# A transformer layer with routed experts on one core: a bias added with the experts' biases, identity products in two waits of TensorE, another order and other banks ahead of the experts, scatters that wait in pairs

## The chip, the cores and the metric

The kernel runs on one core of a Trainium2 chip. The time is device microseconds from the first to the last instruction and what lies around them, median of three runs. A core has TensorE (PE, matmuls into eight PSUM banks), VectorE (DVE), ScalarE (ACT), GpSimd (POOL) and SyncE (SP), which work side by side and wait for each other on semaphores; PE, ACT and DVE share the banks, and DMA queues are fed from SP and POOL here.

## What is computed

```python
x = L0_attn_src                                   # (8, 1024, 128) float32
xn = _layernorm(x)
x = x + attn_layer(xn) + experts(xn)

# attn_layer: attn_out = linear_attention(layer_norm(src, g1, be1))
#   (16 heads of 8, elu + 1 features, kv summed over all rows of a batch)
#   x = src + attn_out
#   h = gelu(layer_norm(x, g2, be2) @ w1 + b1)
#   return x + h @ w2 + b2                        # 128 -> 512 -> 128
# experts: gate = xf @ gate_w; weights, sel = top_k(gate, 2); softmax
#   8 experts, 128 -> 2*256 -> swiglu -> 128, with dense_1_b and dense_2_b
#   out = sum over the two chosen experts of y * weight
```

`softmax` over the two chosen gates makes the two weights of a row sum to one.

## The kernel before

**Stages.** Eight batches b of 1024 rows, each in two halves h of 512. First all batches are normalised, transposed and gated. Then `pe_step(b)` and its partners `act_step(b)` and `dve_step(b)` run, as a pipeline written out by hand: the feed-forward part of batch b (`ff_up` with `w1`, `gelus`, `ff_down` with `w2`), the attention of batch b+1 (`kv_acc`, `attend`, `divide`, `trans_y`, `out_proj`, `second_norm`, `trans_b`) and the projections of batch b+2 (`project_q`, `project_kv`). They run for b = -1 to 4, then come the experts, and then b = 5, 6, 7 (`MID` is 5, `LAST` is 7, `QN` is 14). Each engine's order is the order of the code.

**Experts.** The rows of `xn` are sorted by expert through memory: POOL issues 128 indirect DMAs (`scatter_rows`, 128 rows each, 64 for the first choice and 64 for the second) that write `expert_rows`. When all have landed (semaphores `list_dma`), SP loads tiles of 256 rows (`load_rows`, into `xg`), and 71 tiles (`NM`) go through `rows_up` (transposes), `high_x` on ACT and `low_x` on DVE (a float32 value is split in two float32r parts), `expert_up` (two halves g and v), `swish` on ACT, `limit` and `gate_up` on DVE, `expert_down`, and `out_rows` on ACT; POOL scatters the results to `expert_out` (L468). After the experts SP loads those rows back and DVE adds them (`add_y`, L1078 and L1081), batch by batch, between its other work, and last of all `add_ff(LAST, 0)` and `add_ff(LAST, 1)` (L1001), each followed by the last stores.

**Places that the change and the prediction touch.** `ff_down` (L1337, L1342) opens its bank with a product of ones and `bias_2` (three rows of bf16 that sum to the float32 bias `b2`), and adds 16 products of `hh` and `w2`, which the trace shows as two passes each. `bv_rows` (L631) is a copy of the value bias for `mask_kv`; it stands on ACT behind the four `elu` groups of batch 0. `split_rows_high` and `split_rows_low` on DVE split the experts' bias rows `er_raw` (24 rows of 256 + 128) in three bf16 parts. `scatter_rows` (L437) waits, from its fifth call on, for the call four before it:

```python
free_wait(pool, list_dma[n % 4], 16 * (n // 4))
```

Ahead of the experts `rows_up(0)` waits for `kf_ready` and writes bank 0, `rows_up(1)` bank 1; the first row tiles `xg` are in a place of their own. `split` is true in the step b = 4 alone.

Of the kernel before, what the change touches and what calls it, by code (L numbers as in the profile page):

```python
# [6 lines left out]
P = 128  # L7
# [24 lines left out]
def layer_kernel(nc, x, wqkv, wo, w1, w2, wgate, vecs, ew1, ew2g, erow, out):  # L32
# [37 lines left out]
    with ExitStack() as ctx:  # L70
# [28 lines left out]
        bias_2 = sb("bias_2", [P, GT, D], BF16)  # L99
# [101 lines left out]
        list_dma = [s(f"list_dma_{q}") for q in range(4)]  # L201
# [36 lines left out]

        def list_count(q, n):

            return 16 * ((n - q + 3) // 4)
# [4 lines left out]
        def _(sp):  # L246
# [44 lines left out]
            def load_rows(n, j):  # L291
                u = n % RX
                if n == 0:
                    sp.wait_ge(s("pad_dma"), 16 * (NE + 1))
                    for q in range(4):
                        sp.wait_ge(list_dma[q], list_count(q, LISTS))
# [71 lines left out]
        def _(pool):  # L368
# [66 lines left out]
            def scatter_rows(n, src, index):  # L435
                free_wait(pool, list_dma[n % 4], 16 * (n // 4))
                g.indirect_dma_start(xs, bass.IndirectOffsetOnAxis(ap=index, axis=0), src, None)\  # L437
                    .then_inc(list_dma[n % 4], 16)

            for k in range(2):  # L440
                if k == 1:
# [3 lines left out]
                    for q in range(4):  # L445
                        pool.wait_ge(list_dma[q], list_count(q, NT))
# [27 lines left out]
        def _(act):  # L474
# [35 lines left out]
            def bias_rows():  # L510
                act.wait_ge(s("parts_done"), 1)
                act.wait_ge(s("c_bias"), 4)
                for dst, c, n in ((bias_k, 0, 2), (bias_v, 1, 1), (bias_o, 2, GT), (bias_2, 3, GT)):
# [67 lines left out]
            def act_step(b, ff, att, proj, more, split):  # L581
# [56 lines left out]
            def high_x(n):  # L638
                act.wait_ge(s("xt_done"), n + 1)
                free_wait(act, s("v_done"), n - RT + 1)  # L640
                a.activation(xT_p[:, n % RT, 0, :], banks[:, n % 2, 0:MT], ACT.Copy).then_inc(s("xT_ready"), 1)
# [40 lines left out]
        def _(dve):  # L682
# [92 lines left out]
            def split_rows_high():  # L775
                dve.wait_ge(s("er_in"), 48)
                v.tensor_scalar(er_raw[0:n3, 0:FE], er_raw[0:n3, 0:FE], 1.0, None, ALU.add).then_inc(s("er_step"), 1)
                dve.wait_ge(s("er_step"), 1)
                v.tensor_copy(er_part[0:n3, 0, :], er_raw[0:n3, :]).then_inc(s("er_step"), 1)
                dve.wait_ge(s("er_step"), 2)  # L780
# [3 lines left out]
            def split_rows_low():  # L784
                dve.wait_ge(s("er_step"), 3)
                v.tensor_copy(er_part[0:n3, 1, :], er_rest[0:n3, :]).then_inc(s("er_step"), 1)
                dve.wait_ge(s("er_step"), 4)
                v.tensor_tensor(er_rows[0:n3, :], er_rest[0:n3, :], er_part[0:n3, 1, :], ALU.subtract)\
                    .then_inc(s("er_step"), 1)
                dve.wait_ge(s("er_step"), 5)  # L790
                v.tensor_copy(er_rows[0:2 * NE, :], er_part[0:2 * NE, 1, :]).then_inc(s("er_step"), 1)
                dve.wait_ge(s("er_step"), 6)
# [294 lines left out]
            def dve_step(b, ff, att, proj, more, split):  # L1087
# [28 lines left out]
                if split:  # L1116
                    for n in range(PRE):
                        low_w(n)
# [30 lines left out]
            def low_x(n):  # L1149
                dve.wait_ge(s("xT_ready"), n + 1)  # L1150
                free_wait(dve, s("v_done"), n - RT + 1)
                v.tensor_tensor(xT_p[:, n % RT, 1, :], banks[:, n % 2, 0:MT], xT_p[:, n % RT, 0, :], ALU.subtract)\  # L1152
# [15 lines left out]
            for n in range(2):  # L1168
                low_x(n)
            for h in range(2):  # L1170
# [12 lines left out]
        def _(pe):  # L1183
# [114 lines left out]

            def trans_b(b, h):
# [30 lines left out]
            def ff_down(b, h):  # L1330
# [3 lines left out]
                elif b != LAST:  # L1334
                    pe.wait_ge(s("res_done"), gi)
                bank = down_bank(b, h)
                mm(banks[:, bank, :], ones_b[:, 0:P], bias_2[:, :, :].rearrange("p c n -> p (c n)"),  # L1337
                   start=True, stop=False)
                for f in range(NF):
                    pe.wait_ge(s("gelu_done"), gi * NF + f + 1)  # L1340
                    for t in range(GT):
                        last = mm(banks[:, bank, t * D:(t + 1) * D], hh[:, f, t * P:(t + 1) * P], w2_s[:, f, :],  # L1342
                                  start=False, stop=(f == NF - 1 and t == GT - 1))
                last.then_inc(s("w2_done"), 1)

            def pe_step(b, ff, att, proj):
# [31 lines left out]
                if proj:  # L1378
# [3 lines left out]
                    project_kv(b + 2, 1, (0,))  # L1382
                if att:
# [36 lines left out]
            project_q(0, 1)  # L1420
            pe.wait_ge(s("slots_ready"), 1)
            project_kv(0, 0)
            project_kv(0, 1)
            pe.wait_ge(s("gates_ready"), NBATCH)
            mm(banks[:, 6, 0:D], ones_b[:, 0:P], bias_v[:, 0, :], start=True, stop=True).then_inc(s("bv_done"), 1)
            rank(1, 7)
# [104 lines left out]
```

## Time and profile before

| | |
|---|---|
| median of 3 runs | 514.07 us (512.91 to 514.75) |
| the profiled execution | 514.62 us, its span 512.2 us |
| mean granted clock of TensorE | 0.979 |
| PE, DVE, ACT, POOL busy | 465.1, 398.1, 333.6, 333.9 us |
| scatters of rows (POOL) | 128, from 49.15 us on |
| experts on PE | from 221.06 us to about 438.5 us |

Rows of the trace give the start in us from the span's beginning, then the duration. In a merged row (x6) the duration is from the first start to the last end. A duration has some latency in it, so that starts can lie closer together than one duration. Brackets at the end say how long the engine had been idle before and what it waited for; "issue" is idle time with nothing seen that it waited for.

### The profile page before, as it was taken

How to read it: one execution, taken by the hardware profiler on the slowest of the kernel's cores; microseconds unless marked ns; L12 is line 12 of the kernel's file. 1: busy time of each engine (PE TensorE's matmuls, PEld its weight loads, DVE VectorE, ACT ScalarE, POOL GpSimd, SP SyncE). 2: the span in 40 equal slices, each digit the busy share in tenths (PEclk: the TensorE clock that was granted, in tenths of full speed). 3: DMA queues.
4: the chain of work that ended last, by engine and by line, in shares of the span. 5: the costliest groups of instructions: out<-in, count | busy, mean ns of one | idle time of the engine just before them, and what ended most of it. 6: DMA issues, size and time to landing. Idle time of an engine off the chain costs nothing. (4 is left out here: it accounts for less than half of the span.)

```text
span 512.2 us, 11765 instructions
## 1 busy us (share of the span) xinstructions
PE 465.1 (91%) x3592; PEld 425.8 (83%) x3592; DVE 398.1 (78%) x1009; ACT 333.6 (65%) x761; POOL 333.9 (65%) x329
## 2 busy tenths in 40 slices
PE   2689579899899999969999999999999999999985
PEld 2588468778788888959999999999998999887964
DVE  6989687886969886787777777878777777367997
ACT  2587948595756565667767776777777777447232
POOL 8698777777777777707787777877786778500000
PEclk9999799999999999979999999999999999999989
DMA  7500111111141121536768676868687775195234
GB/s 243 161 3 6 49 54 57 51 55 53 44 137 54 52 73 55 157 90 183 233 198 249 191 244 196 254 187 248 206 243 214 206 223 152 30 374 214 84 123 164
DMA packets 47191, 74.42 MB, mean 145 GB/s; under 512 B 9197, under 2 KB 29561, under 8 KB 47130
## 3 DMA queue, kind: packets, MB, share of 16 engines
q1 hardware_dynamic: 38490, 56.62, 36.3%
q0 software_dynamic: 8640, 17.06, 9.7%
q8 instruction: 29, 0.48, 0.4%
q14 instruction: 32, 0.26, 0.2%
HBM read 51.17 MB, written 23.39 MB: 146 GB/s over the span
## 5 line engine op out<-in xcount | busy, mean ns | idle before, releaser
L437 POOL DMA_INDIRECT expert_rows<-xn_rows,slot_u x128 | 127.4, 995 | 40.8 <-issue 38.7
L1474 PE MATMUL banks<-w_ring,hs 128*128 128x128 f32 x568 | 82.9, 282 | 0.5 <-DVE hs L1165 0.5
L1134 DVE TENSOR_TENSOR w_split<-ew_ring,w_split 128x512 fp32r<-128x512 f32 x71 | 49.2, 694 | 40.3 <-ACT w_split L617 40.2
L1474 PEld LDWEIGHTS banks<-w_ring,hs 128*128 128x128 f32 x568 | 75.4, 193 | 1.6 <-DVE hs L1165 0.7
L468 POOL DMA_INDIRECT expert_out<-bb,xg_first x48 | 55.7, 1160 | 31.9 <-ACT bb L658 14.7
L1460 PE MATMUL banks<-xT_p,w_split 128*128 128x256 f32 x426 | 71.6, 297 | 0.0
L1450 PE MATMUL banks<-xT_p,w_split 128*128 128x256 f32 x426 | 69.2, 299 | 2.2 <-DVE xT_p L1152 2.1
L468 POOL DMA_INDIRECT expert_out<-bb,ek x48 | 56.4, 1176 | 16.6 <-issue 12.5
L1326 PE MATMUL banks<-bT_p,w_p 128*128 128x512 f32 x192 | 54.9, 420 | 9.4 <-ACT hh L578 3.2
L468 POOL DMA_INDIRECT expert_out<-bb,x x46 | 52.8, 1147 | 14.1 <-issue 11.6
L1460 PEld LDWEIGHTS banks<-xT_p,w_split 128*128 128x128 f32 x426 | 61.7, 194 | 0.0
L647 ACT ACTIVATE ysb<-banks,w_ring 128x256 f32<-128x256 f32 x142 | 60.0, 484 | 2.3 <-PE banks L1450 2.2
L1342 PEld LDWEIGHTS banks<-w_s,hh 128*128 128x128 f32 x512 | 59.8, 192 | 0.7
L1342 PE MATMUL banks<-w_s,hh 128*128 128x128 f32 x512 | 59.7, 275 | 0.0
L1450 PEld LDWEIGHTS banks<-xT_p,w_split 128*128 128x128 f32 x426 | 56.2, 193 | 3.7 <-issue 2.7
L578 ACT ACTIVATE hh<-banks,cols 128x512 f32<-128x512 f32 x64 | 42.9, 687 | 18.0 <-PE banks L1326 17.2
L1165 DVE SCALAR_TENSOR_TENSOR hs<-ysb,vm 128x512 f32<-128x512 f32 x71 | 49.2, 693 | 6.5
L1326 PEld LDWEIGHTS banks<-bT_p,w_p 128*128 128x128 f32 x192 | 33.8, 192 | 22.0 <-issue 7.1
L1158 DVE TENSOR_SCALAR vm<-banks 128x512 f32<-128x512 f32 x71 | 48.3, 681 | 3.3 <-PE banks L1462 3.2
L617 ACT ACTIVATE w_split<-ew_ring 128x512 fp32r<-128x512 f32 x71 | 44.8, 630 | 7.3 <-DMA ew_ring<-in_ew 7.1
L1462 PE MATMUL banks<-ones_b,br_ring 128*128 128x256 bf16 x142 | 40.5, 285 | 0.0
L1476 PE MATMUL banks<-br_ring,ones_b 128*128 128x128 bf16 x142 | 31.1, 219 | 0.0
(216 smaller groups left out, 919.3 us busy)
## 6 DMA issues: line engine op xcount, KB each, us to landing
ew_ring<-in_ew SPq DMA_DIRECT2D x71, 256.0 KB
w_ring<-in_ew2g SPq DMA_DIRECT2D x71, 129.0 KB
x_all<-in_src SPq DMA_DIRECT2D x8, 512.0 KB, 4.4
aT_all<-expert_out SPq DMA_DIRECT2D x8, 512.0 KB, 8.3
xn_rows<-expert_out SPq DMA_DIRECT2D x8, 512.0 KB, 9.0
out<-x_all SPq DMA_DIRECT2D x7, 512.0 KB, 2.6
xg_first<-expert_rows SPq DMA_DIRECT2D x24, 132.0 KB
ek<-expert_rows SPq DMA_DIRECT2D x24, 132.0 KB
```

The source lines that it names most:

```text
L437: g.indirect_dma_start(xs, bass.IndirectOffsetOnAxis(ap=index, axis=0), src, None)\
L468: g.indirect_dma_start(ye, bass.IndirectOffsetOnAxis(ap=xg[n % RX][:, t, D:D + 1].bitcast(U32), axis=0), yo[:, n % RY, t, :], None, bounds ...
L617: a.activation(w1_split[:, n % RS, 0, :], ew_ring[:, u, :], ACT.Copy).then_inc(s("w1_high"), 1)
L647: last = a.activation(sg[:, n % 2, f * MT:(f + 1) * MT], banks[:, 2 + n % 2, f * MT:(f + 1) * MT], ACT.Gelu_apprx_sigmoid, bias=w2_ring[:, ...
L1134: v.tensor_tensor(w1_split[:, n % RS, 1, :], ew_ring[:, n % RW, :], w1_split[:, n % RS, 0, :], ALU.subtract).then_inc(s("w1_low"), 1)
L1158: v.tensor_scalar(vm[:, n % 2, :], banks[:, 4 + n % 2, :], 1.0 + LIMIT, 1.0 - LIMIT, ALU.min, ALU.max)\
L1165: v.scalar_tensor_tensor(hs[:, n % 2, :], sg[:, n % 2, :], GATED_LIMIT, vm[:, n % 2, :], ALU.min, ALU.mult).then_inc(s("hs_ready"), 1)
L1326: last = mm(banks[:, UP_BANKS[h][f], :], w1_p[:, w_, f * P:(f + 1) * P], bT_p[:, h, x_, :], start=(i == 0), stop=(i == 2))
L1342: last = mm(banks[:, bank, t * D:(t + 1) * D], hh[:, f, t * P:(t + 1) * P], w2_s[:, f, :], start=False, stop=(f == NF - 1 and t == GT - 1))
L1450: last = mm(banks[:, 2 + n % 2, f * MT:(f + 1) * MT], w1_split[:, n % RS, w_, f * P:(f + 1) * P], xT_p[:, n % RT, x_, :], start=(i == 0), ...
L1460: mm(banks[:, 4 + n % 2, f * MT:(f + 1) * MT], w1_split[:, n % RS, w_, FE + f * P:FE + (f + 1) * P], xT_p[:, n % RT, x_, :], start=(i == 0 ...
L1474: mm(banks[:, 6 + n % 2, t * D:(t + 1) * D], hs[:, n % 2, c * MT + t * P:c * MT + (t + 1) * P], w2_ring[:, u, c * D:(c + 1) * D], start=(c ...
```

## The change

- **Bias.** The product L1337 is gone from `ff_down` (16 calls), and the first real product opens the bank. `b2` is now added once to the second-layer biases of all experts (on 24 rows, in `split_rows_high`); since the two weights of a row sum to one, every row receives it once. For that PE makes one more small product at the start (next to that of `bias_v`), ACT one more copy, `b2_rows`, and DVE one more addition. `bias_2` shrinks from 512 to 128 columns.
- **Identity products.** `stay_warm` multiplies the identity with itself, 16 times ahead of `kv_acc(0)` and 10 times ahead of `trans_b(0, 0)`. The result is not used. Both wait for `bv_saved`, which is now early, since the copy of `bv_rows` has moved ahead of `elu_k(0, 0)`.
- **Order and banks ahead of the experts.** `rows_up(0)` and `rows_up(1)` write banks 4 and 5; they wait for `qf_ready` and `res_done`. On ACT the copies of batch 5 (`evac_b`) stand behind `high_x(0)` and `high_x(1)`, and the table load for the experts behind them; on DVE `split_b` and `add_x1` of batch 5 stand behind `low_x(0)` and `low_x(1)`.
- **Scatters.** `list_dma` has two semaphores instead of four, and only each second scatter waits, for the pair before the last.

```diff
@@ scatters
-                free_wait(pool, list_dma[n % 4], 16 * (n // 4))
+                if n % 2 == 0:
+                    free_wait(pool, list_dma[n // 2 % 2], 32 * (n // 4))
                 g.indirect_dma_start(xs, bass.IndirectOffsetOnAxis(ap=index, axis=0), src, None)\
-                    .then_inc(list_dma[n % 4], 16)
+                    .then_inc(list_dma[n // 2 % 2], 16)
@@ act_step
-                if att:
+                if att and not split:
                     evac_b(b + 1, 0)
                 if proj:
                     elu_k(b + 2, 1)
-                if att and b + 1 != LAST:
+                if att and b + 1 != LAST and not split:
                     evac_b(b + 1, 1)
@@ ACT, start
             elu_q(0, 0)
+            act.wait_ge(s("bv_done"), 1)
+            a.activation(b2_rows[:, :], banks[:, 6, D:2 * D], ACT.Copy).then_inc(s("b2_saved"), 1)
+            a.activation(bv_rows[:, :], banks[:, 6, 0:D], ACT.Copy).then_inc(s("bv_saved"), 1)
             elu_k(0, 0)
             elu_q(0, 1)
             elu_k(0, 1)
-            act.wait_ge(s("bv_done"), 1)
-            a.activation(bv_rows[:, :], banks[:, 6, 0:D], ACT.Copy).then_inc(s("bv_saved"), 1)
@@ ACT, ahead of the experts
-            a.activation(warm[:, 1:2], cols[:, 0:1], ACT.Gelu_apprx_sigmoid)
             for n in range(2):
                 high_x(n)
+            for h in range(2):
+                evac_b(MID, h)
+            a.activation(warm[:, 1:2], cols[:, 0:1], ACT.Gelu_apprx_sigmoid)
@@ split_rows_high
+                dve.wait_ge(s("b2_saved"), 1)
+                v.tensor_tensor(er_raw[0:n3, FE:FE + D], er_raw[0:n3, FE:FE + D], b2_rows[0:n3, :], ALU.add)\
+                    .then_inc(s("er_biased"), 1)
@@ DVE, ahead of the experts
             for n in range(2):
                 low_x(n)
+            for h in range(2):
+                split_b(MID, h)
+            add_x1(MID)
@@ PE
+            def stay_warm(place, n):
+                for _ in range(n):
+                    mm(place, ident[:, :], ident[:, :], start=True, stop=True)
@@ ff_down
-                mm(banks[:, bank, :], ones_b[:, 0:P], bias_2[:, :, :].rearrange("p c n -> p (c n)"),
-                   start=True, stop=False)
@@ pe_step
+                if b == -1:
+                    pe.wait_ge(s("bv_saved"), 1)
+                    stay_warm(banks[:, 6, 0:D], 10)
                 if att:
                     trans_b(b + 1, 0)
@@ PE, start
             rank(1, 7)
+            pe.wait_ge(s("bv_saved"), 1)
+            stay_warm(banks[:, 6, 0:D], 16)
             kv_acc(0)
@@ rows_up
-                if n == 0:
-                    pe.wait_ge(s("kf_ready"), QN - 1)
+                if n < 2:
+                    pe.wait_ge(s("qf_ready"), QN - 1 + n)
+                if n == 1:
+                    pe.wait_ge(s("res_done"), 2 * MID)
```

The order on ACT between the last projections of the first stage and the first expert tile, before (`eq` and `ek` are the features of batch 6, `bT_p` the copy of batch 5 for its feed-forward part, `xT_p` that of the first two expert tiles, `ysb` the output of `swish`):

```order
L547 ACTIVATE eq<-eq 128x512 [waits qe1]
L571 ACTIVATE bT_p<-banks 128x512 [waits w1_done,bt_done]
L557 ACTIVATE ek<-banks 128x512 [waits kf_ready,kv_done]
L559 ACTIVATE vv<-banks 128x4x128 [waits kvacc_done]
L561 ACTIVATE ek<-ek 128x512 [waits ke1]
L571 ACTIVATE bT_p<-banks 128x512 [waits w1_done,bt_done]
L662 ACT_TABLE_LOAD
L662 ACTIVATE warm<-cols 128x1
L641 ACTIVATE xT_p<-banks 128x256 [waits xt_done] x2
L531 ACTIVATE aT_p<-aT_all 128x512 [waits kv_done,aT_ready] x2
L647 ACTIVATE ysb<-banks,w_ring 128x256 [waits g_done]
```

and of the change:

```order
L553 ACTIVATE eq<-eq 128x512 [waits qe1]
L563 ACTIVATE ek<-banks 128x512 [waits kf_ready,kv_done]
L565 ACTIVATE vv<-banks 128x4x128 [waits kvacc_done]
L567 ACTIVATE ek<-ek 128x512 [waits ke1]
L648 ACTIVATE xT_p<-banks 128x256 [waits xt_done] x2
L577 ACTIVATE bT_p<-banks 128x512 [waits w1_done,bt_done] x2
L673 ACT_TABLE_LOAD
L673 ACTIVATE warm<-cols 128x1
L537 ACTIVATE aT_p<-aT_all 128x512 [waits kv_done,aT_ready] x2
L654 ACTIVATE ysb<-banks,w_ring 128x256 [waits g_done]
```

The copies `xT_p` have moved up, ahead of both `bT_p` and of the table load; everything that they passed now lies between them and `ysb`.

On DVE at the same place, before (`w_split` is `low_w`, `vm` is `limit`, `hs` is `gate_up`):

```order
L1134 TENSOR_TENSOR w_split<-ew_ring,w_split 128x512 [waits w1_high] x2
L823 SCALAR_TENSOR_TENSOR qf<-banks,cols,eq 128x512 [waits y_mm_done,qe_ready] x2
L1063 TENSOR_TENSOR bT_p<-banks,bT_p 128x512 [waits w1_done,bT_ready]
L832 SCALAR_TENSOR_TENSOR kf<-banks,ek 128x512 [waits kvacc_done,v_ready,ke_ready] x2
L1063 TENSOR_TENSOR bT_p<-banks,bT_p 128x512 [waits w1_done,bT_ready]
L1068 TENSOR_TENSOR x_all<-x_all,x 128x1024
L1152 TENSOR_TENSOR xT_p<-banks,xT_p 128x256 [waits xT_ready] x2
L816 TENSOR_TENSOR aT_p<-aT_all,aT_p 128x512 [waits kv_done,aTh_ready] x2
L1158 TENSOR_SCALAR vm<-banks 128x512 [waits v_done]
L1165 SCALAR_TENSOR_TENSOR hs<-ysb,vm 128x512 [waits vm_ready,sg_ready]
```

and of the change:

```order
L836 SCALAR_TENSOR_TENSOR qf<-banks,cols,eq 128x512 [waits y_mm_done,qe_ready]
L1152 TENSOR_TENSOR w_split<-ew_ring,w_split 128x512 [waits w1_high]
L836 SCALAR_TENSOR_TENSOR qf<-banks,cols,eq 128x512 [waits y_mm_done,qe_ready]
L1152 TENSOR_TENSOR w_split<-ew_ring,w_split 128x512 [waits w1_high]
L845 SCALAR_TENSOR_TENSOR kf<-banks,ek 128x512 [waits kvacc_done,v_ready,ke_ready] x2
L1170 TENSOR_TENSOR xT_p<-banks,xT_p 128x256 [waits xT_ready] x2
L1076 TENSOR_TENSOR bT_p<-banks,bT_p 128x512 [waits w1_done,bT_ready] x2
L1081 TENSOR_TENSOR x_all<-x_all,x 128x1024
L829 TENSOR_TENSOR aT_p<-aT_all,aT_p 128x512 [waits kv_done,aTh_ready] x2
L1176 TENSOR_SCALAR vm<-banks 128x512 [waits v_done]
```

Here too `xT_p` has moved ahead of the work for batch 5 (`bT_p` and `x_all`), which now follows it.

## Rows read from the trace of the kernel before

**Rows 1.** Scatters L437 by source, the whole stretch; then one of them alone

```profile
L437 POOL DMA_INDIRECT expert_rows<-xn_rows,slot_u x128: 954/964/1576, 49.2 to 216.3; - x128
DMA to landing us min/median/max: 2.3/2.3/4.1
...
DMA to landing us min/median/max: 3.6/3.6/3.6
```

**Rows 2.** POOL in order of time, first two scatters and the last

```profile
49.15 1.38 POOL L437 DMA_INDIRECT expert_rows<-xn_rows,slot_u  x1 [2.09 <-issue]
50.84 1.26 POOL L437 DMA_INDIRECT expert_rows<-xn_rows,slot_u  x1 [0.30 <-issue]
...
216.25 0.97 POOL L437 DMA_INDIRECT expert_rows<-xn_rows,slot_u  x1 [0.30 <-issue]
```

**Rows 3.** SP's queue in order of time, behind the scatters

```profile
218.86 1.36 SPq L305 DMA_DIRECT2D xg_first<-expert_rows  x3
```

**Rows 4.** PE in order of time, ahead of the experts and into them

```profile
216.10 0.60 PE L1306 MATMUL banks<-ident,bb 128*128 128x128 f32 x4
...
217.36 0.60 PE L1306 MATMUL banks<-ident,bb 128*128 128x128 f32 x4
221.06 1.26 PE L1437 MATMUL banks<-ident,xg_first 128*128 128x128 f32 x4 [3.11 <-DMA xg_first<-expert_rows]
223.54 1.62 PE L1450 MATMUL banks<-xT_p,w_split 128*128 128x256 f32 x6 [1.22 <-DVE xT_p L1152]
...
229.26 0.61 PE L1474 MATMUL banks<-w_ring,hs 128*128 128x128 f32 x4
```

**Rows 5.** ACT in order of time, early, and ahead of the experts

```profile
26.91 2.03 ACT L483 ACTIVATE x<-x_all,nbias,rr 128x128 f32<-128x128 f32 x5 [1.35 <-DVE nbias L723]
...
220.12 1.28 ACT L662 ACT_TABLE_LOAD   x1
...
222.35 0.38 ACT L641 ACTIVATE xT_p<-banks 128x256 fp32r<-128x256 f32 x1 [0.43 <-PE banks L1437]
222.64 1.14 ACT L531 ACTIVATE aT_p<-aT_all 128x512 fp32r<-128x512 f32 x2
```

**Rows 6.** DVE in order of time, ahead of the experts

```profile
221.73 1.22 DVE L1068 TENSOR_TENSOR x_all<-x_all,x 128x1024 f32<-128x1024 f32 x1
222.86 0.75 DVE L1152 TENSOR_TENSOR xT_p<-banks,xT_p 128x256 fp32r<-128x256 f32 x2
...
227.75 0.69 DVE L1165 SCALAR_TENSOR_TENSOR hs<-ysb,vm 128x512 f32<-128x512 f32 x1
```

**Rows 7.** Windows: busy of PE, PEld, DVE, ACT, POOL, PE's granted clock, DMA

```profile
221.20:228.10 6.90, 5.55 (x25) 4.73 (x25) 4.65 (x9) 3.87 (x10) 0.00 (x0) 0.51 0.41 114
```

**Rows 8.** PE in order of time, one `ff_down` of 16

```profile
198.31 0.38 PE L1337 MATMUL banks<-bias,ones_b 128*128 128x512 bf16 x1
198.53 3.73 PE L1342 MATMUL banks<-w_s,hh 128*128 128x128 f32 x32
```

**Rows 9.** PE in order of time, behind two early waits, and a later `kv_acc`

```profile
56.44 3.81 PE L1271 MATMUL banks<-vv,kf 128*128 128x129 f32 x16 [4.37 <-DVE kf L832]
...
75.08 1.11 PE L1306 MATMUL banks<-ident,bb 128*128 128x128 f32 x4 [2.93 <-DVE bb L1033]
...
77.51 0.83 PE L1306 MATMUL banks<-ident,bb 128*128 128x128 f32 x4
...
193.04 2.05 PE L1271 MATMUL banks<-vv,kf 128*128 128x129 f32 x16
```

**Rows 10.** The end: DVE, PE and DVE in order of time

```profile
487.15 0.69 DVE L1001 TENSOR_TENSOR x_all<-x_all,banks 128x512 f32<-128x512 f32 x1 [0.19 <-PE banks L1342]
...
494.12 0.52 PE L1337 MATMUL banks<-bias,ones_b 128*128 128x512 bf16 x1
494.48 3.73 PE L1342 MATMUL banks<-w_s,hh 128*128 128x128 f32 x32
...
499.32 0.69 DVE L1063 TENSOR_TENSOR bT_p<-banks,bT_p 128x512 fp32r<-128x512 f32 x1 [0.35 <-ACT bT_p L571]
```

More of the change, by code:

```diff
@@ L98, in layer_kernel @@
         bias_o = sb("bias_o", [P, GT, D], BF16)
-        bias_2 = sb("bias_2", [P, GT, D], BF16)
+        bias_2 = sb("bias_2", [P, 1, D], BF16)
+        b2_rows = sb("b2_rows", [P, D])
         bv_rows = sb("bv_rows", [P, D])
@@ L200, in layer_kernel @@
         ring_in = [s(f"ring_in_{u}") for u in range(RW)]
-        list_dma = [s(f"list_dma_{q}") for q in range(4)]
+        list_dma = [s(f"list_dma_{q}") for q in range(2)]
         back_dma = [s(f"back_dma_{q}") for q in range(4)]
@@ L237, in down_bank, with rows_bank @@
             return 4 if (b, h) == (LAST, 1) else 5
+        def rows_bank(n):
+            return 4 + n if n < 2 else n % 2
         def list_count(q, n):
-            return 16 * ((n - q + 3) // 4)
+            return 16 * (n // 4 * 2 + min(max(n % 4 - 2 * q, 0), 2))
         block = ctx.enter_context(nc.Block())
@@ L294, in load_rows @@
                     sp.wait_ge(s("pad_dma"), 16 * (NE + 1))
-                    for q in range(4):
+                    for q in range(2):
                         sp.wait_ge(list_dma[q], list_count(q, LISTS))
@@ L444, in _ @@
                     g.memset(br_ring[:, :, :], 0.0).then_inc(s("c_ring"), 1)
-                    for q in range(4):
+                    for q in range(2):
                         pool.wait_ge(list_dma[q], list_count(q, NT))
@@ L512, in bias_rows @@
                 act.wait_ge(s("c_bias"), 4)
-                for dst, c, n in ((bias_k, 0, 2), (bias_v, 1, 1), (bias_o, 2, GT), (bias_2, 3, GT)):
+                for dst, c, n in ((bias_k, 0, 2), (bias_v, 1, 1), (bias_o, 2, GT), (bias_2, 3, 1)):
                     a.activation(dst[0:3, :, :], banks[0:3, 6, c * D:(c + 1) * D].rearrange("p (a d) -> p a d", a=1)
@@ L1116, in dve_step @@
                 if split:
-                    for n in range(PRE):
-                        low_w(n)
+                    for h in range(2):
+                        feature_q(b + 2, h)
+                        low_w(h)
+                    for h in range(2):
+                        feature_k(b + 2, h)
+                    return
                 if proj:
@@ L1169, in _ @@
                 low_x(n)
+            for h in range(2):
+                split_b(MID, h)
+            add_x1(MID)
             for h in range(2):
@@ L1342, in ff_down @@
                         last = mm(banks[:, bank, t * D:(t + 1) * D], hh[:, f, t * P:(t + 1) * P], w2_s[:, f, :],
-                                  start=False, stop=(f == NF - 1 and t == GT - 1))
+                                  start=(f == 0 and t == 0), stop=(f == NF - 1 and t == GT - 1))
                 last.then_inc(s("w2_done"), 1)
@@ L1420, in _ @@
             project_q(0, 1)
+            pe.wait_ge(s("gates_ready"), NBATCH)
+            mm(banks[:, 6, 0:D], ones_b[:, 0:P], bias_v[:, 0, :], start=True, stop=True)
+            mm(banks[:, 6, D:2 * D], ones_b[:, 0:P], bias_2[:, 0, :], start=True, stop=True).then_inc(s("bv_done"), 1)
             pe.wait_ge(s("slots_ready"), 1)
```

26 lines of the change are left out of this document (10 added, 16 removed).

## The prediction

> **What bounds the kernel now.** I read the page first: PE is busy for nine tenths of the span, so products taken from it look like time gained. That holds only where PE is what the others wait for, so I went through the stages in order of time, engine by engine, and asked at each border what is waited for last.
>
> The border that decides is the one ahead of the experts. POOL's rows show one unbroken stream of 128 scatters: the first starts at 49.15, the last at 216.25, so one each (216.25 - 49.15) / 127 = 1.316 us, of which about 0.97 is the instruction and 0.30 the gap behind the one before [rows 1, 2]. SP may load the first sorted rows only when the last scatter has landed, 2.3 us after its start, at about 218.55; its load goes out at 218.86 [rows 1, 3]; PE gets the rows at 221.06 after 3.11 us of idle time [rows 4]. PE, ACT and DVE had their own work done at about 218 to 223, so scatters and engines arrive nearly together. The start of the experts is tied to the scatters, whatever PE saves before.
>
> Behind that border PE is busy nearly without gaps for 71 tiles. At the end DVE takes over: it adds the experts' rows and waits for PE only 0.19 us at 487.15 and 0.35 us at 499.32 [rows 10], and then works without a gap until the last stores.
>
> The sum is made against the profiled execution, 514.62 us (span 512.2); the median is 514.07, 0.55 less, and I carry the difference over to it.
>
> **The change part by part.**
>
> *The bias products.* One costs PE not its 0.38 us but the distance to the next start, 0.22 us [rows 8]. Ten of the 16 stand ahead of the experts: 10 x 0.22 = 2.2 us earlier for PE. Of the six at the end, the two of batch 5 stand where PE leads and the others follow: 0.44 us. The two of batch 6 lie beside DVE's chain of additions and the norm of the last batch; of them only DVE's wait of 0.19 us can go. The product at 494.12 (0.36 us to the next start) delays the copy for which DVE waits 0.35 us at 499.32: that wait goes, 0.35. The last one ends before DVE gets there: nothing. Sum of the end: 0.44 + 0.19 + 0.35 = 0.98 us [rows 8, 10]. Bounds: 0.5, if DVE finds another wait in each place, and 1.4, if the batch 6 products count too.
>
> *What the bias costs elsewhere.* One product, one small copy on ACT, one addition on 24 rows on DVE, all ahead of the experts and covered by the slack that the next paragraph works out. The shorter copy of `bias_2` lies before a wait of ACT for DVE of 1.35 us [rows 5] and gives nothing.
>
> *Identity products.* A float32 product of this size is two passes; 32 passes took 3.73 us [rows 8], so 16 products are 3.7 us and 10 are 2.3 us. They go into waits of 4.37 and 2.93 us [rows 9], so they fit with 0.6 us to spare in each. Behind the first wait `kv_acc` took 3.81 us, a later one 2.05 [rows 9]: the granted clock was at its lower level of 1.2 GHz. Behind the second wait the two `trans_b` start 2.43 us apart, later 1.26 [rows 4, 9]. If the clock stays at 2.4 GHz, that is 1.76 + 1.17 = 2.9 us earlier for PE and all that hangs on it. With the bias: 2.9 + 2.2 = 5.1 us. PE would then be ready for the experts near 213 instead of 218, and wait for the scatters. None of the 5.1 reaches the end. Without that cover (an earlier end of the scatters) it would be worth up to 5.1.
>
> The Trainium skill (TensorE: Matmul & The Clock Gate, HAM oscillation) says that TensorE falls to half its clock when it idles between bursts, and the trace agrees with the 3.81 against 2.05 us. By that rule alone the identity products are a gain; the row on the scatters says where it ends.
>
> *Does the stream of scatters start or run otherwise?* Its start hangs on DVE's ranking work, which no edit touches. The second scatter had no wait to make (waits begin with the fifth) and yet stands 0.30 us behind the end of the first, as the last one does [rows 2]. So the gap is not the wait, and dropping each second wait gives nothing. What the pairs can do is harm: a scatter with an even number now waits also for the one three before it, which started 3 x 1.27 = 3.8 us earlier. Less the 0.30 gap, a landing later than about 3.5 us holds POOL. The median is 2.3 and the longest 4.1 [rows 1]; of the 64 landings that are recorded, I found three above 3.5, the shortest 3.6 [rows 1]. Cost: 0 at least, (3.6 - 3.5) + (4.1 - 3.5) = 0.7 at most for what is recorded, if they fall alike. I take 0.25 us, nearer to zero since late landings lie beside SP's big loads, which move.
>
> *The new order ahead of the experts.* Before, the rows come at 221.06 and `expert_up(0)` starts at 223.54, since DVE is first busy with `add_x1` until 222.86 [rows 4, 6]. Now ACT and DVE have nothing else to do when the rows come: half of the four transposes is done at about 221.6, the first copy of ACT takes 0.38 and ends at about 221.95, DVE's `low_x(0)` at 222.35, and PE can start at 222.4: 1.1 us earlier. But the work that was passed now stands ahead of `swish(0)` and `gate_up(0)`. ACT: second copy until 222.7 [rows 5], two `bT_p` (1.1), table load 1.28, a copy of one column (0.1), two `aT_p` (1.14): 226.3 [rows 5]; `swish(0)` ends at 227.0. DVE: two `split_b` at 0.6 apart until 224.5, `add_x1` 1.22, two `split_a` behind ACT's until 227.0, `limit` and `gate_up` 0.69 each with 0.1 between: `hs` is ready at 228.5 [rows 6, 10]. Before it was ready at 227.75 + 0.69 = 228.4 [rows 6]. So `expert_down(0)`, which started at 229.26 [rows 4], can start at 228.5, 0.75 us earlier, if PE is there by then. PE worked at the lower clock until 228.1 [rows 7]; if that moment does not move, `expert_up(1)` ends at 228.8 and the gain is 0.45. I take 0.65. Bounds: 0, if ACT's longer chain makes itself felt, and 1.1, the whole lead of `expert_up(0)`.
>
> *Sum:* -0.98 - 0.65 + 0.25 = -1.4 us, from 514.6 to 513.2 for the profiled execution, 512.7 for the median.
>
> **The rivals.**
>
> *The early gain reaches the end.* If the scatters ended sooner, PE's 5.1 us would come on top: 514.1 - 1.4 - 5.1 = 507.6. It needs the 0.30 gap to shrink for each second scatter, by 5.1 / 64 = 0.08 us or more. Against it: the gap is there without a wait. Chance 0.06.
>
> *The pairs slow the stream (the other side).* Each four scatters now take 1.27 + 0.30 + L or 5.06 us, whichever is longer, L being the landing; so each 0.1 us of L above 3.5 costs 32 x 0.1 = 3.2 us. It decides from an L of 3.6 us in the middle of the distribution: -1.4 + 3.2 = +1.8, 515.9. For it: landings of 3.6 to 4.1 exist. Against it: the median is 2.3, as low as the minimum. Chance 0.08.
>
> *The stream changes by chance.* 128 scatters at the usual 0.96 us would be 122.9 us, the mean of 0.995 makes it 4.5 us more; single ones take up to 1.58 [rows 1]. If the engines' new timing makes that a fifth to a third more or less, the experts start 0.9 to 1.5 us later or earlier: 511.5 or 514.0. The Trainium skill (SBUF — State Buffer, two separate sides) says that VectorE can keep GpSimd from writing descriptors while it holds their shared port, by which a moved VectorE could lengthen or shorten single scatters; no row here shows that as the cause. Chance 0.16, half to each side.
>
> *The longer chain on ACT and DVE takes the lead back.* If `hs` of the first tile comes 1 us later than worked out, the order is worth less than nothing: -0.98 + 0.25 + 0.3 = -0.4, 513.6. For it: ACT's chain has 4.6 us of work in a row where it had 1.5 before. Chance 0.10.
>
> *The sum as worked out.* Chance 0.60.
>
> **How the numbers follow.** About 0.3%, 1.54 us here, is what a measurement of this kernel can tell from no change; the forecast of -1.4 lies just inside. The bounds of the terms give -2.5 (end 1.4, head 1.1, pairs 0) to +0.2 (0.5, 0, 0.7), 511.6 to 514.3; the 0.60 falls to 0.29 faster and 0.31 same. Faster: 0.29 + 0.06 + 0.08 = 0.43. Same: 0.31 + 0.08 + 0.10 + 0.01 = 0.50. Slower: 0.07. The range leaves out the first rival and most of the second, and widens a little for the third: 511.3 to 514.5.
>
> **What would show each step right or wrong.** In the changed profile: the first scatter at 49.15 and the last near 216.3 to 217; gaps of 0.30 on both kinds of scatters; PE's clock full from 50 to about 215; the last `trans_b` of the first stage near 213, then some 8 us of idle time ended by the DMA of `xg_first`; `expert_up(0)` 1.3 us behind the start of the first `rows_up` (2.5 before) and `expert_down(0)` 7.4 us behind it (8.2 before); at the end no wait of DVE at the last `bT_p`. The prediction is wrong if the last scatter starts more than 1.5 us away from 216.25, in either direction, or if the two waits of DVE at the end stay.

## The result, and the profile after

The change takes 518.4 us (median of 5 runs, 517.79 to 520.7) against 514.07 before, also the median of 5: ratio 1.0096, 95% interval 1.0068 to 1.0123. By the medians it is 4.3 us slower where I forecast 1.4 us faster, outside my range. The profiled execution took 520.7 us and is the slowest of the five, so its rows show 2.3 us more than the median; its span is 519.0, 6.8 us longer than before. Its page begins:

```profile
span 519.0 us, 11846 instructions
## 1 busy us (share of the span) xinstructions
PE 463.9 (89%) x3620; PEld 426.9 (82%) x3629; DVE 396.9 (76%) x1010; ACT 332.8 (64%) x762; POOL 334.2 (64%) x329
...
PEclk9999999999999999858999999999999999999998
```

All engines are as busy as before, within 1.3 us. So the loss is in waits, and the rows that follow put it ahead of the experts. The scatters, grouped by source (as [rows 1]), with what the engine waited for:

```profile
L443 POOL DMA_INDIRECT expert_rows<-xn_rows,slot_u x128: 953/964/1788, 49.2 to 224.0; - x128
its engine sat idle before it (us, times) until:
  issue: 42.0, 121
  DMA expert_rows<-xn_rows,slot_u: 3.9, 6
...
DMA to landing us min/median/max: 2.3/2.3/4.2
```

The first starts where it did, the last at 224.03 instead of 216.25 [rows 2]: 7.8 us of the stream's length, more than the whole loss. Of the 7.8 us 2.1 are longer instructions (the scatters were busy for 129.5 us, not 127.4), and the rest are gaps. POOL in order of time shows the two kinds of gaps:

```profile
99.33 0.96 POOL L443 DMA_INDIRECT expert_rows<-xn_rows,slot_u  x1 [0.30 <-issue]
100.61 0.96 POOL L443 DMA_INDIRECT expert_rows<-xn_rows,slot_u  x1 [0.31 <-issue]
101.87 0.95 POOL L443 DMA_INDIRECT expert_rows<-xn_rows,slot_u  x1 [0.30 <-issue]
104.31 0.95 POOL L443 DMA_INDIRECT expert_rows<-xn_rows,slot_u  x1 [1.49 <-DMA expert_rows<-xn_rows,slot_u]
...
201.85 0.97 POOL L443 DMA_INDIRECT expert_rows<-xn_rows,slot_u  x1 [0.30 <-issue]
206.23 0.98 POOL L443 DMA_INDIRECT expert_rows<-xn_rows,slot_u  x1 [3.41 <-issue]
```

The first four rows are the mechanism of my second rival: the scatter at 104.31 has an even number (40) and waits for the one three before it, from 99.33, whose landing took 4.2 us. Four such waits (scatters 14, 26, 40, 56) add 0.73, 0.14, 1.19 and 0.29 us to the usual 0.30. Together they are 2.3 us. The gap of 3.41 is larger than all four, 3.1 us above the usual, and is another matter: scatter 113 (counted from 0, as all here) has no wait in the code.

The rest of the profile, PE and SP in order of time (as [rows 3, 4, 9]):

```profile
51.93 3.74 PE L1323 MATMUL banks<-ident 128*128 128x128 f32 x32
...
70.79 2.40 PE L1323 MATMUL banks<-ident 128*128 128x128 f32 x20
...
212.51 0.60 PE L1332 MATMUL banks<-ident,bb 128*128 128x128 f32 x4
228.76 1.20 PE L1469 MATMUL banks<-ident,xg_first 128*128 128x128 f32 x4 [15.64 <-DMA xg_first<-expert_rows]
230.58 1.62 PE L1482 MATMUL banks<-xT_p,w_split 128*128 128x256 f32 x6 [0.63 <-DVE xT_p L1170]
...
236.85 0.61 PE L1502 MATMUL banks<-w_ring,hs 128*128 128x128 f32 x4
...
446.30 0.66 PE L1502 MATMUL banks<-w_ring,hs 128*128 128x128 f32 x4
```

```profile
226.57 1.36 SPq L310 DMA_DIRECT2D xg_first<-expert_rows  x3
```

PE's last `trans_b` of the front starts at 212.51 instead of 217.36 [rows 4], 4.85 us earlier, and PE then waits 15.64 us. From 446.30, the last product of the second layer of the last expert tile, to the end are 72.7 us; the same row of before stands at 438.00, 74.2 us ahead of its end.

At the end of the profile DVE no longer waits at the two places that I named [rows 10]; `add_ff`, as an example:

```profile
494.39 0.68 DVE L1014 TENSOR_TENSOR x_all<-x_all,banks 128x512 f32<-128x512 f32 x1
```

### The profile page after: what moved, and what is told of

It is laid out like the page before. It is cut to its first block and busy times, and to the rows that moved or that the text cites. A ratio compares the mean times of both kernels' runs of the same rounds, so it can differ in the third digit from the quotient of the medians.

```text
span 519.0 us, 11846 instructions
## 1 busy us (share of the span) xinstructions
PE 463.9 (89%) x3620; PEld 426.9 (82%) x3629; DVE 396.9 (76%) x1010; ACT 332.8 (64%) x762; POOL 334.2 (64%) x329
## 5 line engine op out<-in xcount | busy, mean ns | idle before, releaser
L443 POOL DMA_INDIRECT expert_rows<-xn_rows,slot_u x128 | 129.5, 1011 | 46.3 <-issue 42.0
L474 POOL DMA_INDIRECT expert_out<-bb,xg_first x48 | 54.3, 1132 | 30.4 <-ACT bb L665 14.5
L1352 PE MATMUL banks<-bT_p,w_p 128*128 128x512 f32 x192 | 53.8, 413 | 10.5 <-ACT hh L584 3.4
L1170 DVE TENSOR_TENSOR xT_p<-banks,xT_p 128x256 fp32r<-128x256 f32 x71 | 29.7, 418 | 14.1 <-ACT xT_p L648 14.0
```

The lines of the kernel that those rows point to most:

```text
L474: g.indirect_dma_start(ye, bass.IndirectOffsetOnAxis(ap=xg[n % RX][:, t, D:D + 1].bitcast(U32), axis=0), yo[:, n % RY, t, :], None, bounds ...
L1352: last = mm(banks[:, UP_BANKS[h][f], :], w1_p[:, w_, f * P:(f + 1) * P], bT_p[:, h, x_, :], start=(i == 0), stop=(i == 2))
```

## The experiments

### The scatters' waits

First the waits alone, in both directions. `a_old_waits`, the change with the old waits:

```diff
-                if n % 2 == 0:
-                    free_wait(pool, list_dma[n // 2 % 2], 32 * (n // 4))
+                free_wait(pool, list_dma[n % 4], 16 * (n // 4))
```

> The changed kernel with the scatters' old waits (four semaphores, each scatter waits for the one four before it), all else as changed. Theory 'pairs': the pair wait holds POOL behind late landings, so the gaps above 0.33 us in the stream go, the last scatter starts near 218 (busy time as in the changed kernel, gaps 0.30) or earlier, and the time falls from 518.4 to 512.5 to 515. Rival 'timing': the stream is longer because engines and SP's weight loads lie elsewhere beside it, whatever the waits: long gaps stay, last scatter at 221 to 224, time 517 to 519.

Measured: 514.34 us (12 runs), ratio to before 1.0013 (0.9995 to 1.0030). Last scatter at 219.38, between my two numbers. One long gap stayed, of 1.14 us: scatter 120 waits for 116, which had started at 204.27 and of which the last landing event stands at 209.93, 5.7 us later. So even four scatters back can hold POOL.

```profile
210.19 1.00 POOL L442 DMA_INDIRECT expert_rows<-xn_rows,slot_u  x1 [1.14 <-DMA expert_rows<-xn_rows,slot_u]
```

`b_pair_waits` has the reverse edit, in the kernel before.

> The kernel before with the pair waits alone. Theory 'pairs': gaps of 0.4 to 3.4 us appear in the stream of scatters, the last one starts 3 to 8 us later than 216.25, time 517 to 521. Rival 'timing': the stream stays as it was, gaps of 0.30 throughout, time 513.5 to 514.5.

Measured: 516.27 us against 513.65, ratio 1.0073 (1.0044 to 1.0102), last scatter at 218.91. Time and last scatter lie just below the ranges that I gave, but the loss is clear. POOL in order of time, late in the stream:

```profile
199.77 0.97 POOL L438 DMA_INDIRECT expert_rows<-xn_rows,slot_u  x1 [1.87 <-issue]
...
209.35 0.97 POOL L438 DMA_INDIRECT expert_rows<-xn_rows,slot_u  x1 [0.72 <-DMA expert_rows<-xn_rows,slot_u]
...
212.08 0.97 POOL L438 DMA_INDIRECT expert_rows<-xn_rows,slot_u  x1 [0.49 <-DMA expert_rows<-xn_rows,slot_u]
```

`a_wide_waits`, the change with pairs that wait for the pair four back:

```diff
-                    free_wait(pool, list_dma[n // 2 % 2], 32 * (n // 4))
+                    free_wait(pool, list_dma[n // 2 % 4], 32 * (n // 8))
```

> The changed kernel with pairs over four semaphores: each second scatter waits for the pair four back, so a scatter started 7 or 8 scatters earlier (about 9 us). No landing seen so far (at most 4.2 us) can hold it. Theory 'pairs': no gaps, last scatter near 218, time 512.5 to 514.5, the same as with the old waits or up to 1 us less. Rival 'timing': gaps and time as in the changed kernel, 517 to 519.

Measured: 514.21 us, 1.0007 (0.9991 to 1.0023). Every gap between scatters is 0.30 again; the last starts at 218.24.

`a_again` is the change once more:

> The changed kernel again, unchanged. If the gap of 3.41 us at 202.8 is a fixed part of it, it comes again at the same scatter, and the last scatter starts near 224. If it is a matter of one execution, this profile lacks it or has it elsewhere, and the last scatter starts near 220.6. Time 518.4 either way.

Measured: 519.37 us, 1.0117 (1.0076 to 1.0158). The gap at scatter 113 came again, with 1.53 us, and one of 1.41 at scatter 116, which waits for 113; the last scatter starts at 222.34.

```profile
203.32 0.97 POOL L443 DMA_INDIRECT expert_rows<-xn_rows,slot_u  x1 [1.53 <-issue]
```

So the pair waits cost 4 to 5 us in the change (518.4 to 519.4 against 514.2 to 514.3) and 2.6 in the kernel before. That is settled by both directions. What isn't: how much of it is the waits themselves. Above the usual 0.30 us the long gaps add up to 5.4, 2.9 and 2.3 us in the profiles of the change, of `a_again` and of `b_pair_waits`; 3.1, 1.2 and 1.6 of that stand at scatter 113. Its gap is in all three profiles of kernels with pair waits (3.41, 1.53, 1.87) and in none of the other kernels, which show 0.30 or 0.31 there, but that scatter has no wait. In the changed kernel it ends 0.23 us after scatter 112 has landed, but in `a_again` it ends at 203.32, before 112 has landed (last event at 203.72), so the landing of 112 isn't the cause. SP's eleven loads of weights lie around that gap in the changed kernel (199.60 to 205.38), but in `b_pair_waits` they begin at 204.13, behind it; so this block of loads isn't the cause either. No run tells what is.

### Why the change gains nothing without the pair waits

Without them the change is no faster than the kernel before, though its end is 1.5 us shorter. The place is again the stream. The scatters by source, for before, `a_wide_waits` and `w_bias_back` (below) were busy for 127.4, 129.6 and 128.5 us; for the second the row is

```profile
L443 POOL DMA_INDIRECT expert_rows<-xn_rows,slot_u x128 | 129.6, 1013 | 40.8 <-issue 38.6 <-DMA expert_rows<-xn_rows,slot_u 1.8 <-POOL xn_rows L455 0.3
```

I laid each scatter longer than 1.03 us beside VectorE's rows. Two places, POOL and DVE in order of time; first `a_wide_waits`:

```profile
192.60 1.22 DVE L1081 TENSOR_TENSOR x_all<-x_all,x 128x1024 f32<-128x1024 f32 x1
192.92 1.75 POOL L443 DMA_INDIRECT expert_rows<-xn_rows,slot_u  x1 [0.31 <-issue]
194.97 0.97 POOL L443 DMA_INDIRECT expert_rows<-xn_rows,slot_u  x1 [0.30 <-issue]
```

and the same place in the kernel before:

```profile
193.36 0.96 POOL L437 DMA_INDIRECT expert_rows<-xn_rows,slot_u  x1 [0.30 <-issue]
193.50 1.22 DVE L1068 TENSOR_TENSOR x_all<-x_all,x 128x1024 f32<-128x1024 f32 x1
194.63 0.97 POOL L437 DMA_INDIRECT expert_rows<-xn_rows,slot_u  x1 [0.30 <-issue]
```

The addition ends at 193.82 in the first, the scatter that began during it at 194.67, 0.85 later. In the second the scatter was there 0.14 us before the addition and is not lengthened, and the next comes when the addition has 0.09 us left. Of 16 long scatters of `a_wide_waits` 13 end 0.83 to 0.85 us behind an operation of VectorE that has all its inputs in SBUF (twelve with two inputs, one cast); the other three lie at VectorE's ranking work. None follows `bT_p` or `add_ff`, which read a bank. So a scatter that begins while such an operation runs does its work only after it. The fourteen profiles together say so too. Of the scatters that began at least 0.05 us into a TENSOR_TENSOR or SCALAR_TENSOR_TENSOR and at least 0.3 us ahead of its end, all 137 were held (lengthened by more than 0.06 us) where its inputs lay in SBUF, and one of 281 where one input was a bank. The scatters that end behind an SBUF operation make 4.6 us of extra length in `a_wide_waits` and 2.7 in the kernel before: 1.9 of the 2.2 us.

The Trainium skill (SBUF — State Buffer, Who interferes with whom) says the same: GpSimd and a VectorE operation with two SBUF inputs exclude each other for a whole instruction when GpSimd reads SBUF, and who issues first decides. For GpSimd these rows agree, with 0.84 us. For VectorE they don't: in the second row group the scatter was first, and the addition took its usual 1.22 us; in no profile did it take more than 1.28. The same section infers that `tensor_tensor` doesn't hold up GpSimd's writing of descriptors; the scatters here are DMAs issued by GpSimd, and they were held.

Four tests of that. `w_no_adds` takes the operation away:

```diff
+                if b <= MID:
+                    xs_ = xs_[:, 0:8]
-                v.tensor_tensor(xs_, xs_, x1[...], ALU.add)
+                v.tensor_tensor(xs_, xs_, x1[...][:, 0:xs_.shape[1]], ALU.add)
```

> The wide-wait kernel with all but 8 of 1024 columns of the addition x_all += x1 left out for batches 0 to 5 (the output lacks that sum). In the wide-wait kernel four scatters that began while this addition ran ended 0.83 to 0.85 us after it and were 2.04 us longer than 0.965 in total (0.09, 0.39, 0.77, 0.79). Theory 'VectorE holds POOL': those four go back to 0.96, so the scatters' busy time falls from 129.6 to about 127.6 us (other long ones may come or go with VectorE's earlier work, within 1 us) and the last scatter starts near 216.2, not 218.24. Rival 'something else makes single scatters long' (memory traffic, the table loads of ACT beside them): 129 to 130 us, last scatter near 218.

Measured, in a single run: busy 129.3 us, last scatter at 217.93, 514.31 us. By the sum the rival has it. But no scatter beside `x_all` is long any more; instead VectorE came earlier everywhere, and others fell into its operations:

```profile
173.87 2.06 POOL L443 DMA_INDIRECT expert_rows<-xn_rows,slot_u  x1 [0.30 <-issue]
```

with two `aT_p` (all SBUF) in a row from 173.81 to 175.09, 0.85 us before its end. So taking one operation out moves the phases of all behind it, and one such profile can't tell the theories apart.

`w_stt` changes the form of the instruction:

```diff
-                v.tensor_tensor(xs_, xs_, x1[...], ALU.add)
+                v.scalar_tensor_tensor(xs_, xs_, 1.0, x1[...], ALU.mult, ALU.add)
```

> The wide-wait kernel with x_all += x1 and the low half of the split of aT written as SCALAR_TENSOR_TENSOR (times 1.0) in place of TENSOR_TENSOR; same operands, all in SBUF, same result. Theory 'the form holds POOL': scatters beside these operations go back to 0.96; busy time falls from 129.6 to about 125.9 us, last scatter near 214.5, and the time to 514.2 - 3.7 = 510.5 if PE is ready (it is, at about 213 to 217). Rival 'two SBUF inputs hold POOL, whatever the form': busy time 128 to 131 us, time 513 to 515.

Measured: 514.23 us, 1.0004 (0.9984 to 1.0024); busy 130.7 us. The form makes no difference:

```profile
189.57 1.21 DVE L1081 SCALAR_TENSOR_TENSOR x_all<-x_all,x 128x1024 f32<-128x1024 f32 x1
189.88 1.74 POOL L443 DMA_INDIRECT expert_rows<-xn_rows,slot_u  x1 [0.30 <-issue]
```

The pair of runs that decides adds the same time on VectorE at the same four places, once with two SBUF inputs, once with one. `w_extra_two` and `w_extra_one`:

```diff
@@ add_x1, for b < 4
+                    v.tensor_tensor(aT_all[...], x1[...], x1[...], ALU.add)      # w_extra_two
+                    v.tensor_reduce(aT_all[...], x1[...], AX_X, ALU.add)         # w_extra_one
```

> The wide-wait kernel with four useless additions on VectorE, each 1.22 us over 128x1024 float32 with both inputs in SBUF, directly ahead of x_all += x1 of batches 0 to 3. Theory 'an operation with two SBUF inputs holds POOL': VectorE now holds it for 2.44 us in a row instead of 1.22; a scatter that begins in it, at a random place in its 1.27 us cycle, is held 1.8 instead of 0.6 us in the mean, so the scatters' busy time grows by 4 x 1.2 = 4.8 us (3 to 6), from 129.6 to 132.6 to 135.6, the last starts at 221 to 224, and the time is 517 to 520. Rival 'the long scatters are memory traffic or chance': 129 to 130.5 us, time 514 to 515.

> The same with four TENSOR_REDUCE over the same 128x1024 float32 (about 1.2 us each, one SBUF input) in place of the additions: the same time on VectorE, at the same places. Theory 'two SBUF inputs': no hold, busy time of the scatters 129 to 130.5 us (phases shift, 1 us either way), last scatter 217.5 to 219.5, time 513.5 to 515. Rival 'any work of VectorE in SBUF holds POOL': as with the additions, 517 to 520.

Measured: 516.73 us with two inputs (1.0034, 1.0014 to 1.0055) and 514.38 with one (0.9987, 0.9966 to 1.0008); busy 131.5 and 128.9 us, last scatter at 220.28 and 217.73. The first of the four places, with two inputs:

```profile
78.23 1.21 DVE L1082 TENSOR_TENSOR aT_all<-x 128x1024 f32<-128x1024 f32 x1
79.26 2.15 POOL L443 DMA_INDIRECT expert_rows<-xn_rows,slot_u  x1 [0.31 <-issue]
79.36 1.21 DVE L1083 TENSOR_TENSOR x_all<-x_all,x 128x1024 f32<-128x1024 f32 x1
```

and with one:

```profile
78.30 1.21 DVE L1082 TENSOR_REDUCE aT_all<-x 128x8 f32<-128x1024 f32 x1
79.34 0.96 POOL L443 DMA_INDIRECT expert_rows<-xn_rows,slot_u  x1 [0.30 <-issue]
79.43 1.21 DVE L1084 TENSOR_TENSOR x_all<-x_all,x 128x1024 f32<-128x1024 f32 x1
```

The scatter waits for both additions (80.57 + 0.84 = 81.41), and not for the reduction. The cost is real: 2.6 us of busy time and 2.4 us of time between the two runs. It is less than I worked out from random phases: against `a_wide_waits` the busy time grew by 1.9 us, not by 3 to 6, and 516.73 lies just below the 517 to 520 that I gave.

### The terms of the sum

`w_bias_back` is the wide-wait kernel with the bias part undone (the addition on VectorE's 24 rows stays, as a multiplication by one):

```diff
+                mm(banks[:, bank, :], ones_b[:, 0:P], bias_2[...], start=True, stop=False)
```

> The wide-wait kernel with the bias products back in ff_down and no bias in the experts' rows (this part alone undone). My prediction gave it 0.98 us, all behind the experts (0.5 to 1.4). By the profiles so far the stretch from the first product of the last expert tile's second layer to the end is 74.2 and 73.7 with the products and 72.7 without: 1.0 to 1.5. Theory: that stretch is 73.7 to 74.2 again and the time 515.2 to 515.7. Rival 'something else shortened the end': 72.7, and 514.2. The front may shift the stream by up to 1 us either way.

Measured: 513.39 us, 0.9976 (0.9960 to 0.9992): faster, not slower. Both of my statements missed the sum, yet the term was there. The last product of the second layer of the last tile, in `a_wide_waits` (span 513.0) and then in `w_bias_back` (span 511.7):

```profile
440.24 0.66 PE L1502 MATMUL banks<-w_ring,hs 128*128 128x128 f32 x4
```

```profile
437.81 0.66 PE L1501 MATMUL banks<-w_ring,hs 128*128 128x128 f32 x4
```

From there to the end are 72.8 and 73.9 us: the products cost 1.1 us. VectorE's wait at `add_ff` is back with them, 0.22 us at 486.91; the one at the last `bT_p`, which I priced at 0.35, is not. But with them the scatters are busy for 128.5 instead of 129.6 us, and the last starts at 217.36 instead of 218.24. Another 1.6 us lie inside the 71 tiles, where the edit does not act: from the first `expert_down` to the last it is 209.9 and 208.2 us here, and 207.4 to 210.2 over all fourteen profiles.

`w_old_order` undoes the order and the banks ahead of the experts, as in the diff of the change.

> The wide-wait kernel with the old order and banks ahead of the experts (only this part undone). My prediction gave the order 0.65 us (0 to 1.1). Theory as predicted: 0.65 slower than the wide-wait kernel, expert_up(0) about 2.5 us behind the first transposes and expert_down(0) about 8.1 behind, 514.9. Rival 'the clock's return decides': expert_down(0) at 7.4 to 8.2 behind as in all runs so far, no difference beyond 0.3 us, 514.2. Since VectorE's work of batch 5 stands earlier again, the last scatter may move by up to 1 us either way.

Measured: 514.61 us, 1.0004 (0.9990 to 1.0018). The rival has it: `expert_up(0)` starts 1.79 us behind the first transposes and `expert_down(0)` 7.60, with the old order as with the new one (1.79, 7.39). PE alone with the old order:

```profile
223.83 1.14 PE L1458 MATMUL banks<-ident,xg_first 128*128 128x128 f32 x4 [10.91 <-DMA xg_first<-expert_rows]
225.62 1.62 PE L1471 MATMUL banks<-xT_p,w_split 128*128 128x256 f32 x6 [0.65 <-DVE xT_p L1164]
```

The start of `expert_down(0)` goes with the moment at which the clock returns to 2.4 GHz. With the clock back 6.6 us behind the first transposes it stood 7.6 behind them here, with the old order; in `a_old_waits`, with the new one, 6.5 and 7.5. In the change (new order) the two are 7.6 and 8.1, in `b_pair_waits` (old order) 7.7 and 8.1. This is read from the profiles; no run moves that moment alone. Windows (as [rows 7]) from the first transposes to the clock's return, for `w_old_order` and `a_old_waits`:

```profile
223.83:230.40 6.57, 5.92 (x26) 5.17 (x27) 3.40 (x6) 3.55 (x8) 0.00 (x0) 0.50 0.42 119
224.13:230.60 6.47, 5.88 (x26) 5.06 (x27) 5.07 (x8) 5.59 (x12) 0.00 (x0) 0.50 0.40 121
```

Last, an attempt at the half clock of the first tiles [rows 7]. `w_warm_border` puts 22 identity products ahead of the first transposes, `w_gated_warm` 16 at once and 28 when scatters 122 and 123 have landed:

```diff
+                if n == 0:
+                    stay_warm(banks[:, 4, 0:D], 16)
+                    pe.wait_ge(list_dma[1], list_count(1, LISTS))
+                    stay_warm(banks[:, 4, 0:D], 28)
```

> The wide-wait kernel with 22 identity products ahead of the first transposes of the expert rows, in PE's wait of 6.3 us for the scatters. Theory: PE's clock stays at its upper level through the wait, so the first tile's products (half clock for 5.4 us in the wide-wait kernel, 7.0 in the kernel before) run at full clock: expert_down(0) starts about 5.3 instead of 7.4 us after the first transpose, ACT and VectorE permitting; 1.5 to 2.5 us off the time, 512 to 512.7. Rival 'ACT's and VectorE's longer chain ahead of swish(0) and gate_up(0) ends last': the start of expert_down(0) stays 7.0 to 7.4 behind, gain under 0.5 us, 513.7 to 514.2.

> The wide-wait kernel with 16 identity products right behind the last transposes of the front, and 28 (6.5 us) that start when the pair of scatters 122 and 123 has landed, about 7.5 us ahead of the expert rows. With 22 products at once PE was idle again for 6.36 us, and the granted clock was at half until 6.5 us into the first tile. Theory: now less than 1.5 us of idle time is left ahead of the first transposes, the clock is at its upper level all through, and expert_down(0) starts 5 to 6.5 us behind them, not 7.4: time 512 to 513. Rival 'the chain of ACT and VectorE ends last': clock full, but expert_down(0) still 7.0 or more behind; the second and third tile gain anyway, 513 to 513.8.

Measured: 513.41 us, 0.9985 (0.9971 to 0.9998), and 515.76 us, 1.0015 (0.9992 to 1.0038). In the first the products were over at 218.6, PE was idle for 6.36 us, and the clock was at half again. In the second only 0.89 us were left:

```profile
218.17 6.52 PE L1323 MATMUL banks<-ident 128*128 128x128 f32 x56 [1.57 <-DMA expert_rows<-xn_rows,slot_u]
225.57 0.98 PE L1473 MATMUL banks<-ident,xg_first 128*128 128x128 f32 x4 [0.89 <-DMA xg_first<-expert_rows]
227.15 1.56 PE L1486 MATMUL banks<-xT_p,w_split 128*128 128x256 f32 x6 [0.59 <-DVE xT_p L1170]
...
232.76 0.71 PE L1506 MATMUL banks<-w_ring,hs 128*128 128x128 f32 x4 [0.26 <-DVE hs L1183]
```

Windows of it (as [rows 7]) show the clock at 2.4 GHz up to 227 and at 1.2 for about three us behind:

```profile
225.00:226.00 1.00, 0.43 (x2) 0.20 (x2) 0.00 (x0) 0.00 (x0) 0.00 (x0) 1.00 0.89 251
226.00:227.00 1.00, 0.42 (x3) 0.20 (x2) 0.42 (x1) 0.80 (x3) 0.00 (x0) 1.00 0.94 238
227.00:228.00 1.00, 0.85 (x4) 0.89 (x5) 0.93 (x2) 0.98 (x3) 0.00 (x0) 0.60 0.74 226
228.00:229.00 1.00, 1.00 (x7) 1.00 (x5) 1.00 (x3) 1.00 (x1) 0.00 (x0) 0.50 0.67 252
```

PE was busy for 0.85 us from 225 to 227, and then the clock fell. `expert_down(0)` stood 7.19 us behind the transposes and now waited for DVE's `hs`: the rival's chain of ACT and DVE ends last, as expected by it, while "clock full" was wrong in both theories. In that profile the stream was long too (busy 130.9, last scatter at 220.91). The median of 515.76 lies above what both theories gave; why the stream is longer there, no run tells.

None of the twelve kernels beats the kernel before by more than 0.3%. The best are `w_bias_back` (513.39) and `w_warm_border` (513.41). Splitting VectorE's two-input operations into shorter ones with others between them would be the next thing to try; it was not run, and whether it helps is not shown.

## Why the prediction was wrong

**The stream's start: right.** 49.18, as forecast.

**"Dropping each second wait gives nothing": right**; gaps of 0.30 stayed on both kinds of scatters.

**The pairs' harm: this term failed.** I took 0.25 us, 0.7 at most, and gave the rival on the other side 0.08. They cost 4 to 5 us. The threshold was right in the main: in nine of the eleven gaps that a landing ended (three profiles with pair waits and `a_old_waits`), POOL went on 0.26 to 0.27 us after the last landing event, so that about 3.5 us was free. A landing of 3.57 us just held (scatter 26 of `a_again`, by 0.06 us), and those of 3.16 and 3.26 in the same profile did not. In two cases of the changed kernel it took longer, for which I have no reason: the landing from 99.33 was there at 103.54 and POOL went on at 104.31, 0.77 later; scatter 53, at 120.87 with a landing of 3.3 us, held scatter 56 until 124.94, also 0.77 later. What was off is the number and the size of late landings: I priced three of the 64 that the trace of before gives a landing for, the longest of 4.1 us, and took the other half as if it had none. In the change the landing events of the other half show two such, 4.6 us for scatter 11 and 3.7 for scatter 23, which hold scatters 14 and 26. The waits that follow from landings come to 2.3, 1.7 and 0.7 us in the change, in `a_again` and in `b_pair_waits`. The rival's mechanism, late landings that now hold POOL, is what happened in this part; its condition (the middle of the distribution beyond 3.6) was not met: the median stayed at 2.3. The rest, 3.1, 1.2 and 1.6 us, is the gap at scatter 113. No step of mine had it, and its cause stays open.

**The stream by chance: the second failed step.** I left its length alone in the sum and gave a change of 0.9 to 1.5 us the chance 0.16. With everything but the pair waits the busy time grew by 2.2 us and the last scatter came 2.0 us later, more than the rival's 0.9 to 1.5. Which way VectorE's new timing would move the stream, no step of mine could tell. The mechanism that I cited there, VectorE against GpSimd, is now shown for two SBUF inputs; I should have looked for it in the profile of before, where the rows were: of its long scatters, those beside `x_all` and `aT_p` end 0.83 to 0.85 us behind them.

**The front of PE: right.** 4.85 us of 5.1, and none of it reached the end. The identity products took 3.74 and 2.40 us and left waits of 0.80 and 0.66, and the clock from 50 to 212 was 1.00 instead of 0.97.

**The order ahead of the experts: wrong in kind.** `expert_up(0)` came 1.8 us behind the transposes (forecast 1.3), `expert_down(0)` 8.1 in the change and 7.4 in `a_wide_waits` (forecast 7.4), and with the old order 7.6. The lead of `expert_up(0)` that I credited to the order comes by itself once VectorE has finished `add_x1` before the rows arrive, which an earlier front or later scatters bring about: `b_pair_waits`, with the old order and the old front, shows 1.79 too. And `expert_down(0)` goes with the return of the clock, whose moment I had held fixed: with either order it stands 7.5 to 7.6 us behind when the clock is back after 6.5, and 8.1 when it is back after 7.6. I counted a gain for the order that it doesn't give.

**The end: right, a little small.** 1.1 us by `w_bias_back` and 1.5 between the two profiles, forecast 0.98 (0.5 to 1.4).

Together, in the profiles of `a_wide_waits` and of the kernel before: the last scatter 2.0 us later, from there to `expert_down(0)` 0.9 less, the 71 tiles 1.1 more (by the spread of 207.4 to 210.2 us, which no edit explains), the end 1.5 less. That is 0.8 us more, as the spans say (513.0 and 512.2); in the medians it is 514.21 against 513.65. The pairs come on top with 4 to 5 us.

## What to carry to other kernels

A stream that is issued back to back at fixed steps, with a wait on a DMA at distance k, has slack of k steps less the landing less the restart (mostly 0.27 us here, twice 0.77); price a shorter distance by the tail of the landings, not by the median, and allow for those that the trace gives no landing for. Where such a stream sets the border, what another engine does to it counts more than what engines gain ahead of it: look at what runs beside each instruction that is longer than its fellows. And a term worked out for one edit must be worked out again with the other edits in place.

## What the runs showed of the hardware

- An indirect DMA's instruction on POOL that begins while VectorE works with two inputs in SBUF ends 0.83 to 0.85 us after VectorE's operation (0.88 at most, in `w_stt`), whether it is TENSOR_TENSOR or SCALAR_TENSOR_TENSOR; two such in a row hold it for both. A TENSOR_REDUCE of the same length (1.21 us), and additions that read one input from a bank, don't. If the scatter begins ahead of VectorE's operation (0.14 us at 193.36 in the kernel before), it isn't held, and the operation isn't lengthened either.
- From a landing to the next instruction that waited for it on POOL 0.26 to 0.27 us passed in nine cases of four profiles, and 0.77 in two of the changed kernel.
- Single landings of scatters took up to 5.7 us (scatter 116 of `a_old_waits`), where the median is 2.3.
- TensorE's clock fell from 2.4 to 1.2 GHz behind 2 us in which PE was busy for 0.85 us, although 6.5 us of products without a gap stood just ahead (`w_gated_warm`).
